# Deeper buffers for three softmax tiles, one held batch of loads and a new set of instruction orders in a decoder layer

## The edit

The buffers of ek go from 2 to 3, those of eq from 2 to 4 and those of pt_sb from 2 to 4, with the waits that guard their reuse moved to match. The queue of SyncE waits for the first half of wq before it issues the bias rows and all initial loads behind them. The places in WHEN are new for all engines. The three products on zeros at the head of TensorE's program are issued from WHEN now, still as its first work; the two other places for such products have a count of zero. Three small edits: one sum of two values is a reduce, one GpSimd wait is added, and the DMA scratch is set to 512.

```diff
+EK, EQ = 3, 4
 WHEN (all of it is new; excerpts)
 sp   -"late_loads": [[108, 1124]]
      +"late_loads": [[357, 1105]]
 pe   -"fold": [[265, 303, 496, 548, 579, 661]]
      +"fold": [[259, 294, 493, 579, 648, 670]]
      -"queries": [[483, 518, 574, 605, 648, 699, 740, 802], ...
      +"queries": [[479, 514, 540, 570, 600, 635, 730, 753], ...
      -"combine": [[684], [1047], [1568], ...
      +"combine": [[529], [1023], [1550], ...
      +"warm": [[-1, 67, 4448]]
 act  -"split_xw": [[45, 125]], "bias_tables": [[130]], "split_up": [[417, 516, 869, 1087]]
      +"split_xw": [[45, 311]], "bias_tables": [[125]], "split_up": [[225, 267, 379, 698]]
+WARM = (3, 0, 0)
-        prob, pt_sb, qt = ..., sb("pt_sb", [P, 2, DM]), ...
+        prob, pt_sb, qt = ..., sb("pt_sb", [P, GROUPS, DM]), ...
-        ek, eq, ekt = sb("ek", [P, 2, DM]), sb("eq", [P, 2, DM]), ...
+        ek, eq, ekt = sb("ek", [P, EK, DM]), sb("eq", [P, EQ, DM]), ...
             sp.dma_start(tab[:], tables).then_inc(ld_tab, 16)
+
+            sp.wait_ge(ld_wq[0], 16)
             sp.dma_start(eqt[:, 0]..., bias_rows...)
...
-                turn(BT, ek[:, u % 2, :]).then_inc(kt_ps.sem, 1)
+                turn(BT, ek[:, (UNITS * p + u) % EK, :]).then_inc(kt_ps.sem, 1)
...
+            def warm(part):
+                if part == 0:
+                    pe.wait_ge(zeroed, 2)
+                for _ in range(WARM[part]):
+                    if part < 2:
+                        pe.matmul(C0[:], vout[:, 0, :], vout[:, 0:KC, :].rearrange("p h n -> p (h n)"), start=True,
+                                  stop=True)
+                    else:
+                        pe.matmul(BK[:], ident, wo_sb[:, 0, :], start=True, stop=True)
...
-                eqt_ps.wait(dve, p, v - 1)
-                dve.tensor_tensor(heads(eq[:, v % 2, :]), heads(BQ[:]),
+                eqt_ps.wait(dve, p, v + 1 - EQ)
+                dve.tensor_tensor(heads(eq[:, (UNITS * p + v) % EQ, :]), heads(BQ[:]),
...
-                dve.tensor_tensor(rsum[:], top8[:, 0:1], top8[:, 1:2], ALU.add).then_inc(lg_sum.sem, 1)
+                dve.tensor_reduce(rsum[:], top8[:, 0:2], ALONG_FREE, ALU.add).then_inc(lg_sum.sem, 1)
...
-                ao_ps.wait(act, p, g // 2)
-                turn_out("prob", p, g, pt_sb[:, g % 2, :], BT[:])
+                ao_ps.wait(act, p, 0)
+                turn_out("prob", p, g, pt_sb[:, g, :], BT[:])
...
-                kt_ps.wait(act, p, u - 1)
-                act.activation(ek[:, u % 2, :], BK[:], ACT.Exp, bias=kneg[:, u:u + 1],
+                kt_ps.wait(act, p, u + 1 - EK)
+                act.activation(ek[:, (UNITS * p + u) % EK, :], BK[:], ACT.Exp, bias=kneg[:, u:u + 1],
...
+                    pool.wait_ge(lo_g, 1)
...
-    nc = _bacc.Bacc("TRN2", target_bir_lowering=False, num_devices=1)
+    nc = _bacc.Bacc("TRN2", target_bir_lowering=False, num_devices=1, dynamic_dma_scratch_size=512)
```

More of the change, by code:

```diff
@@ L39 @@
     "sp": {
[L40 to L45, removed]
+        "load_xt": [[0], [129], [362], [1115], [1343], [1783], [2598], [2876]],
@@ L46 @@
+        "load_x": [[1], [134], [1110], [1788], [2040], [2593], [3173], [3676]],
+        "load_c": [[2], [124], [352], [1016], [1249], [1957], [2367], [2866]],
+        "load_ct": [[3], [426], [1011], [1793], [2372], [2871], [3168], [4073]],
+        "late_loads": [[357, 1105]],
+        "store": [[1952], [2603], [3135], [3666], [4068], [4452], [4580], [4740]],
     },
     "pe": {
-        "keys": [[67, 91, 124, 165, 190, 238, 286, 324], [365, 392, 438, 487, 514, 565, 600, 634], [759, 807,
[3 rows of a table removed]
-        "keys_turn": [[95, 129, 186, 207, 247, 282, 339, 370], [434, 458, 478, 523, 570, 596, 630, 811], [956,
[3 rows of a table removed]
@@ L56 @@
[L56 to L72, removed]
[3 rows of a table removed]
@@ L76 @@
-        "queries_turn": [[543, 610, 643, 694, 754, 798, 831, 876], [935, 1041, 1076, 1108, 1277, 1298, 1368,
[4 rows of a table removed]
[L81 to L92, removed]
@@ L93 @@
-        "shared": [[1239, 1281, 1351, 1460], [1781, 1880, 1941, 2023], [2449, 2471, 2497, 2576], [3013, 3030,
-            3056, 3131], [3563, 3585, 3660, 3686], [4071, 4093, 4149, 4175], [4408, 4470, 4487, 4517], [4671,
-            4688, 4705, 4723]],
+        "keys": [[67, 91, 124, 160, 186, 212, 249, 316], [357, 383, 430, 454, 484, 519, 565, 605], [734, 796,
[3 rows of a table added]
+        "keys_turn": [[95, 129, 191, 207, 221, 277, 331, 362], [425, 449, 475, 488, 524, 561, 596, 746], [942,
[3 rows of a table added]
+        "project_in": [[109, 133], [434, 458], [807, 826], [1364, 1383], [1887, 1911], [2385, 2404], [2948,
+            2968], [3490, 3509]],
@@ new lines @@
+        "k_turn": [[148], [474], [841], [1403], [1926], [2420], [2988], [3529]],
+        "q_turn": [[155], [510], [852], [1424], [1944], [2442], [2998], [3539]],
+        "scores": [[170, 225], [545, 614], [870, 926], [1469, 1565], [2009, 2106], [2482, 2643], [3024, 3168],
+            [3570, 3714]],
+        "vout": [[197]],
+        "prob_turn": [[242, 255, 290, 312], [644, 665, 701, 725], [1060, 1079, 1207, 1251], [1613, 1632, 1710,
+            1775], [2122, 2141, 2265, 2278], [2659, 2707, 2799, 2831], [3184, 3197, 3327, 3372], [3759, 3811,
+            3894, 3908]],
@@ new lines @@
+        "fold": [[259, 294, 493, 579, 648, 670]],
+        "values": [[282, 325], [693, 740], [1280, 1284], [1798, 1803], [2179, 2297], [2732, 2856], [3224, 3397],
+            [3830, 3946]],
+        "project": [[340, 366], [757, 779], [1299, 1320], [1817, 1839], [2328, 2350], [2884, 2905], [3420,
+            3442], [3972, 3993]],
+        "context": [[389], [974], [1499], [2041], [2593], [3131], [3677], [4161]],
+        "queries": [[479, 514, 540, 570, 600, 635, 730, 753], [858, 905, 946, 1010, 1051, 1102, 1180, 1203],
[3 rows of a table added]
@@ new lines @@
+        "combine": [[529], [1023], [1550], [2091], [2665], [3203], [3749], [4212]],
+        "queries_turn": [[574, 610, 630, 687, 774, 801, 822, 866], [917, 1144, 1176, 1189, 1290, 1316, 1338,
[4 rows of a table added]
+        "attend": [[707, 886], [1261, 1406], [1743, 1950], [2305, 2498], [2837, 3040], [3378, 3586], [3876,
+            4071], [4270, 4374]],
+        "o_turn": [[912], [1433], [1979], [2526], [3069], [3615], [4098], [4401]],
+        "o_return": [[959], [1485], [2026], [2578], [3117], [3662], [4146], [4448]],
@@ new lines @@
+        "x2_turn": [[1038], [1535], [2077], [2629], [3188], [3734], [4206], [4487]],
+        "routing": [[1065, 1084], [1599, 1618], [2126, 2145], [2693, 2712], [3234, 3253], [3777, 3796], [4231,
+            4245], [4508, 4522]],
+        "hidden": [[1116, 1148], [1637, 1682], [2191, 2237], [2758, 2803], [3285, 3331], [3842, 3912], [4301,
+            4333], [4537, 4565]],
+        "hidden_turn": [[1185, 1198], [1715, 1733], [2269, 2287], [2866, 2875], [3368, 3412], [3958, 3963],
+            [4365, 4393], [4592, 4601]],
@@ L96 @@
+        "shared": [[1212, 1233, 1342, 1438], [1780, 1865, 1927, 1987], [2425, 2460, 2530, 2561], [2927, 3002,
+            3073, 3095], [3464, 3544, 3623, 3645], [4015, 4037, 4103, 4129], [4405, 4422, 4452, 4469], [4607,
+            4624, 4641, 4658]],
+        "warm": [[-1, 67, 4448]],
     },
     "dve": {
-        "c_low": [[47], [342], [742], [1329], [1857], [2390], [2915], [3468]],
-        "split_xw": [[58, 250]],
-        "key_max": [[73, 107, 133, 171, 221, 256, 299, 336], [372, 398, 445, 495, 526, 575, 607, 736], [772,
[3 rows of a table removed]
@@ L104 @@
-        "split_wq": [[79, 86, 94, 100]],
[L105 to L125, removed]
[3 rows of a table removed]
@@ L129 @@
-        "query_sub": [[502, 539, 595, 634, 690, 722, 779, 825], [889, 943, 982, 1053, 1104, 1127, 1283, 1322],
[3 rows of a table removed]
-        "query_sum": [[518, 563, 614, 648, 728, 766, 793, 846], [909, 994, 1004, 1075, 1196, 1203, 1306, 1340],
[3 rows of a table removed]
-        "query_rec": [[525, 594, 626, 673, 735, 778, 806, 854], [921, 1020, 1045, 1087, 1209, 1211, 1313, 1347],
[3 rows of a table removed]
-        "fold": [[551, 601, 760, 1021]],
-        "key_rec": [[680], [869], [1314], [1978], [2723], [3324], [3467], [4235]],
-        "key_scale": [[702], [1081], [1646], [2186], [2767], [3339], [3829], [4297]],
@@ L156 @@
-        "residual_c": [[1941], [2383], [2876], [3399], [4008], [4409], [4600], [4767]],
-        "statistics_3": [[1948], [2426], [3041], [3485], [4031], [4417], [4607], [4775]],
-        "mean_var_3": [[1955], [2483], [3067], [3576], [4046], [4424], [4615], [4782]],
-        "finish_c": [[2001], [2601], [3190], [3588], [4180], [4435], [4626], [4793]],
+        "c_low": [[47], [339], [720], [1236], [1797], [2354], [2853], [3425]],
+        "split_xw": [[58, 415]],
+        "key_max": [[73, 107, 133, 166, 193, 227, 276, 323], [364, 399, 436, 464, 492, 535, 573, 707], [750,
[3 rows of a table added]
@@ new lines @@
+        "split_wq": [[79, 86, 94, 100]],
```

(154 more changed lines are left out.)

26 lines of the change are left out of this document (removed), and 90 rows, old and new, of the table WHEN.

## The program it belongs to

```python
def attn(x, Wq, Wkv, Wo):            # 32 heads of 16, one shared key/value head, causal, with ALiBi
    q = (x @ Wq).reshape(b, s, 32, 16); kv = x @ Wkv; k, v = kv[..., :16], kv[..., 16:]
    scores = einsum('bqhd,bkd->bhqk', q, k) * 16 ** -0.5 + bias     # -inf above the diagonal
    return einsum('bhqk,bkd->bqhd', softmax(scores), v).reshape(b, s, 512) @ Wo
def xattn(x, ctx, Wq, Wkv, Wout, b_out, g):     # linear attention, 8 heads of 64 channels, the 64 rows are channels
    q = softmax(einsum('oc,bcn->bon', Wq, x) by head over channels) * 64 ** -0.5
    k, v = split(einsum('oc,bcn->bon', Wkv, ctx)); k = softmax(k over n)
    out = Wout @ (einsum of (k v^T) with q) + b_out
    return (out - mean) * rsqrt(var + 1e-5) * g
def ffn(x, gate, up, down, fc1, fc2, expert, gamma, beta):
    w = top_k(x @ gate, 2)[0].sum(-1)
    shared = relu(x @ up) ** 2 @ down
    routed = ((x @ fc1) @ expert * w) @ fc2
    return layernorm(shared + routed, gamma, beta)
x = layernorm(x + attn(x)); x = layernorm(x + xattn(x, ctx)); x = layernorm(x + ffn(x))
```

## The kernel as it stood

| what | value |
| --- | --- |
| median of 3 runs | 501.74 us |
| profiled execution | 502.19 us |
| its span in the trace | 500.4 us |
| TensorE (PE) busy | 468.3 us, 94% |
| VectorE (DVE) busy | 375.7 us, 75% |
| ScalarE (ACT) busy | 283.7 us, 57% |
| GpSimd (POOL) busy | 174.3 us, 35% |
| chain that ended last | PE 69%, DVE 13%, ACT 6%, issue 5%, POOL 3%, DMA 2% |

### Its profile

One profiled execution on the slowest core, in us unless ns is written; L12 is line 12 of the kernel. 1 busy time (PEld: TensorE's weight loads), 2 busy tenths in 40 slices (PEclk: granted clock), 3 DMA queues, 4 the chain that ended last, 5 costly groups with the idle time before them and its releaser, 6 DMA issues.

```text
span 500.4 us, 8305 instructions
## 1 busy us (share of the span) xinstructions
PE 468.3 (94%) x2966; PEld 311.9 (62%) x2966; DVE 375.7 (75%) x789; ACT 283.7 (57%) x563; POOL 174.3 (35%) x178
## 2 busy tenths in 40 slices
PE   6989999889999999999999999999999999999793
PEld 2745666458665866668565677558675765575471
DVE  5585899976589876798689976897689867885523
ACT  5676776756664676657654667347674565444020
POOL 1140373444433342334433431344152434333211
PEclk9999999999999999999999999999999999999887
DMA  8930020005100002000100300030000100000000
GB/s 264 388 140 24 0 77 9 1 2 192 61 23 21 23 11 97 21 22 1 43 3 10 117 2 1 1 106 1 1 23 0 43 1 2 22 1 22 1 21 21
DMA packets 7896, 22.73 MB, mean 45 GB/s; under 512 B 880, under 2 KB 1008, under 8 KB 7344
## 3 DMA queue, kind: packets, MB, share of 16 engines
q1 hardware_dynamic: 7856, 22.21, 12.6%
HBM read 20.11 MB, written 2.10 MB: 44 GB/s over the span
## 4 chain that ended last, share of the span: by engine, by line
PE 69%; DVE 13%; ACT 6%; issue 5%; POOL 3%; DMA 2%; SPq 1%; POOLq 0%; ACTq 0%; DVEq 0%
PE bank L509 36%; PE bank L517 17%; PE bank L655 5%; PE bank L690 5%; PE bank L596 3%; DMA mt<-in_xwq_t 2%; DVE xs L802 2%; PE bank L662 1%; ACT ekt L1070 1%; DVE qmax L925 1%; PE bank L590 1%; DVE qsum L935 1%; DVE eq L930 1%; POOL eq L1336 1%; PE bank L613 1%
## 5 line engine op out<-in xcount | busy, mean ns | idle before, releaser
L1336 POOL TENSOR_TENSOR eq<-eq,qrec 128x512 f32<-128x512 f32 x64 | 69.3, 1084 | 151.0 <-DVE qrec L939 151.0
L1070 ACT ACTIVATE ekt<-bank 128x512 f32<-128x512 f32 x64 | 38.2, 597 | 51.0 <-PE bank L517 28.3
L509 PE MATMUL bank<-down_sb,cw 128*128 128x512 f32 x128 | 59.6, 594 | 0.0
L911 DVE TENSOR_REDUCE kneg<-bank 128x1 f32<-128x512 f32 x64 | 43.3, 677 | 17.8 <-PE bank L509 17.6
L1070 ACT ACTIVATE eqt<-bank 128x512 f32<-128x512 f32 x64 | 38.2, 597 | 32.4 <-PE bank L517 31.9
L935 DVE TENSOR_REDUCE qsum<-eq 128x8 f32<-128x512 f32 x64 | 43.3, 677 | 16.2 <-ACT eq L1191 15.9
L925 DVE TENSOR_REDUCE qmax<-bank 128x8 f32<-128x512 f32 x64 | 43.6, 681 | 14.2 <-PE bank L509 13.7
L1191 ACT ACTIVATE eq<-eq 128x512 f32<-128x512 f32 x64 | 40.2, 628 | 23.2 <-DVE eq L930 23.1
L1329 POOL TENSOR_TENSOR prob<-prob,srec 128x512 f32<-128x512 f32 x32 | 34.3, 1071 | 52.5 <-DVE srec L889 52.4
L1173 ACT ACTIVATE ek<-bank,kneg 128x512 f32<-128x512 f32 x64 | 43.8, 685 | 13.6 <-DVE kneg L911 11.0
L930 DVE TENSOR_TENSOR eq<-bank,qmax 128x512 f32<-128x512 f32 x64 | 43.8, 684 | 9.6 <-PE bank L517 9.0
(11 more groups left out here) (134 smaller groups left out, 1083.4 us busy)
## 6 DMA issues: line engine op xcount, KB each, us to landing
c<-in_ctx SPq DMA_DIRECT2D x8, 512.0 KB, 3.9
xt_in<-in_xt SPq DMA_DIRECT2D x8, 256.0 KB, 2.6
ct<-in_ctx_t SPq DMA_DIRECT2D x8, 256.0 KB, 3.3
x<-in_x SPq DMA_DIRECT2D x8, 256.0 KB, 3.8
down_sb<-in_up_w SPq DMA_DIRECT2D x2, 1024.0 KB, 14.6
down_sb<-in_down_w SPq DMA_DIRECT2D x1, 2048.0 KB, 8.1
out<-cw SPq DMA_DIRECT2D x8, 256.0 KB, 2.0
cw<-in_wq SPq DMA_DIRECT2D x2, 544.0 KB, 7.1
```

The costliest lines, as they stand in the source:

```text
L509: ins = pe.matmul(o, l, r, start=start and j == 0, stop=stop and j == n - 1)
L911: dve.tensor_reduce(kneg[:, u:u + 1], BK[:], ALONG_FREE, ALU.max, negate=True).then_inc(k_neg.sem, 1)
L1070: return act.activation(o, i, ACT.Copy, scale=scale)
L1336: pool.tensor_tensor(w, w, qrec[:, v, :, None].broadcast_to([P, XH, XD]), ALU.mult)\
```

## Measured

The kernel now needs 2.4% less time.

The changed kernel takes 489.38 us, the median of 4 runs (488.52 to 490.18), against 501.56 us for the kernel before: a ratio of 0.9762 with a 95% interval of 0.9737 to 0.9786. That is 12.2 us faster. The profiled execution took 488.52 us, with a span of 486.7 us. It was the fastest of the four, and the profiled execution of the kernel before was slower than its median, so the two spans differ by 13.7 us, a little more than the medians.

A forecast was written before the change was run, and what follows sets the result against it. The prediction took TensorE to bound the kernel, busy 468.3 us of a 500.4 us span. From 501.7 us it took 4 us in the middle and 1 us in the head, giving 496.7 us, range 492.5 to 500.6 us.

The forecast's parts named there:

- the middle term: Between head and tail: deeper buffers and new orders bring back about 4 us of TensorE's 13.6 us idle, 0.8 per cent.
- the zero for the tail: Tail from 460 us, 13.2 us idle: a serial chain of one last pair at clock 0.85; no gain counted.
- TensorE bounds the kernel: Whole span: TensorE busy 468.3 of 500.4 us; gain only from 32.1 us idle or products stretched while waiting for data.
- stretched products: On TensorE: products lengthened while they wait for data, named as a possible source of gain beside idle time; no size given.
- deeper buffers let the units run ahead: Middle: deeper ek and eq let coming units' products, exponentials and sums run before an older unit's transpose; pt_sb uncouples probabilities from values.
- the head gives about 1 us: Head, up to 25 us: held loads bring wq sooner, new order removes ScalarE's wait for cross-attention query weights; about 1 us.
- the held loads could make it 503 us: Later weights land late, TensorE and ScalarE wait; some 5 us loss eats the gain: 503 us; slower by over 0.2%: 0.09.

## Looking back

### Why the prediction was right in its direction and wrong in its size

The prediction was 496.7 us, with a range from 492.5 to 500.6 us: a gain of 4 us in the middle of the run, 1 us in its head and nothing in its tail. The kernel took 489.38 us. The mechanism, an order that spends the deeper buffers on TensorE's waits, came as forecast; the size of the middle term failed, and the zero for the tail.

**The main cause.** The kernel became 12.2 us faster because of the new order of its instructions between the first input projection and the last attention product, an order that only the deeper buffers admit. That middle shrank from 446.02 to 435.90 us, 10.1 of the 13.7 us between the two profiled spans. The runs show that it is order and depth together. With the deeper buffers alone in the old order the kernel took 500.92 us, 0.2% less than before, and its middle took 445.44 us. With the new order put in as well, and nothing else (the loads not held), it took 489.06 us, and its middle 436.00 us. With the new order sorted anew by a simple rule (an engine takes next what can start first) and two buffers of each tile it took 544.72 us, and with the deep buffers under the same rule 501.93 us, so depth is worth 42.8 us to orders that this rule makes. And these 501.93 us against 489.38 us show that depth isn't enough without the exact order: in the sorted order 29 of TensorE's 514 operations and 55 of ScalarE's 498 had left their sequence. Not shown is which moves of which engine made the gain (about 200 of TensorE's operations, 300 of VectorE's and 220 of ScalarE's changed their sequence), nor what each of the three tiles' depth gave by itself.

**Why the old two buffers can't carry the new order.** It follows from the listing. In the first pair the new places of TensorE put the fourth query product (570) ahead of the first turn of a query unit (574). The product waits until the third unit is subtracted into eq, and with two buffers that subtraction waits for the first unit's turn. TensorE would wait for itself, so the order as it stands can't run with two buffers. Whether another order with two buffers could come as low stays open.

**Forecast: TensorE bounds the kernel, and the gain comes from its waits in the middle.** Right. Its waits for xs, the input of the query units, fell from 3.8 to 0.7 us and those for drained key turns from 3.1 to 1.2 us, and its share of the chain rose from 69% to 80%.

**Forecast: about 4 of the 13.6 us of idle time in the middle come back.** This is the term that failed: the middle became 10.1 us shorter. The waits named for it add up to 6.9 us (3.8 us for xs and 3.1 us for drained key turns), and why 4 us of the idle time should come back wasn't worked out. The idle time from the input projection to the last attention product fell from 14.17 to 8.61 us (446.02 less 431.85 us busy, 435.90 less 427.29 us busy), that is 5.6 us, the kind of gain that was forecast. Another 2.1 us are eight products that the new order carried behind the last attention product, where TensorE had stood idle (its busy time in that stretch of 11.3 us rose from 8.41 to 10.55 us). The remaining 2.4 us came out of time that the profile had called busy (431.85 - 427.29 us, less the 2.1 us that moved). The prediction named stretched products as a source and then gave them no size. The 64 products that stood for xs show it: they count 31.9 us of busy time before and 30.9 us after, as their wait goes from 3.8 to 0.7 us. In the whole middle TensorE stood idle for more than 0.15 us 36 times before and 28 times after. The Trainium skill says on its page "Perfetto Trace Analysis", under "Identifying the Most-Contended Engine", that the busy share of products is not a good measure of how close TensorE is to its limit, because products are pipelined. The trace agrees: apart from the eight that moved, the same products count 2.4 us less of busy time in the middle.

**Forecast: deeper buffers let the units run ahead.** Only as far as the order lets them. With depth alone VectorE's idle time ahead of the subtraction into eq fell from 9.6 to 0.8 us, and the waits for the next query and key products grew by 2.6 and 4.3 us. TensorE stood for xs 3.8 us, as before. Each engine's program is fixed, so a buffer that comes free early is used only where the program has something to put there.

**Forecast: the tail gives nothing.** Wrong in two ways. The new order filled 2.1 us of idle time in the stretch from the last attention product to the last turn (transpose) of x2; this is counted above. Behind that turn the profiled run was 2.9 us shorter, with a granted clock of 0.94 instead of 0.80: the products of the routing followed each other at 0.12 us instead of 0.22 us, which is 2.4 against 1.2 GHz, the clock's two levels. In the traces this goes with the filled stretch ahead of it, in which TensorE is idle for 0.8 us instead of 2.9 us. In all five kernels with 16 products of the shared layer in that stretch (the changed one, with the loads not held, the new order sorted anew with either depth, and the old order with its tail filled, where the idle time is 1.4 us), the 24 routing products took 2.86 to 2.88 us. In the four with 12 they took 5.15 us (before), 4.40 us (depth alone), and 4.39 and 2.87 us (the old order sorted anew with the deeper and with two buffers). So an unfilled tail can run at the high clock too, and with one trace of each kernel it isn't shown that the filling keeps it. Filling the tail doesn't pay by itself either: with one product group of the next-to-last pair moved into the tail of the old order the kernel took 501.86 us, and in its trace what it won behind the last turn of x2 it lost ahead of it. The main gain doesn't hang on the clock: at the same mean clock over the whole run, 0.987, two runs of the changed kernel took 489.9 us on average and six of the kernel before 501.3 us, so 11.4 us remain.

**Forecast: the head gives about 1 us, through held loads and the new order of the splits.** The size fits, but it may be luck: the first input projection starts at 11.79 instead of 12.59 us, and the start differs between traces without such a cause. In a kernel with the very head of the one before it is 12.30 us. With the new order sorted anew it is 13.36 us, though the loads and ScalarE's program up to the split of wq are those of the changed kernel. The held loads gave nothing that the time shows: without them the kernel took 489.06 us.

**Forecast: the held loads could make it 503 us, through late weights.** This was the strongest way to the other side. It didn't come: the kernel is as fast with the loads held as without (489.38 and 489.06 us).

### What to carry to other kernels

Where every engine runs a fixed program, buffer depth and instruction order are one change: depth alone moved the wait from one line to the next for 0.2%, and the order that uses it gave 2.4%. An order made with one set of depths need not carry over to another: here the new order can't run with two buffers. Small moves in it can cost all that it brought, so time the whole order on the chip. When an engine at 94% busy is judged for headroom, count also what the order can lift out of its busy time and into idle time elsewhere; here this was 4.6 of the 10.1 us (431.85 less 427.29 us).

### What the runs showed that was not expected

The granted clock of the tail differs between runs of one and the same instruction order, in the kernel before and with depth alone: 0.80 and 0.89 behind the last turn of x2, for 30.49 and 29.22 us, with the 24 routing products in 5.15 and 4.40 us. A wait of 1.62 us ahead of a query turn was followed by an attention product group of 3.37 us instead of 1.95 us in the old order with its tail filled. And moving 29 of 514 TensorE operations, 27 of 668 on VectorE, 55 of 498 on ScalarE and 21 of 165 on GpSimd cost 12.6 us with the buffers unchanged.
